# Two sparse attention layers: queries of four pairs made between the layers, transposes one step ahead, edge weights read from PSUM

**Profiler page.** The page is one execution under the profiler, slowest core; times in us unless marked ns, Lnnn a source line. Parts: engine busy times, 40 slices in busy tenths (PEclk is TensorE's granted clock), DMA queues, the critical chain, the costliest instruction groups (busy, mean ns, idle before and its releaser), DMA issues. The chain is left out here.

```text
span 169.3 us, 3666 instructions
## 1 busy us (share of the span) xinstructions
PE 143.1 (85%) x1050; PEld 124.0 (73%) x1050; DVE 123.5 (73%) x582; ACT 97.7 (58%) x285; POOL 126.0 (74%) x211
## 2 busy tenths in 40 slices
PE   1788999988999999997988767599999999694950
PEld 0476888965999999986976655589997898584830
DVE  2069978973885879698797813664889879889792
ACT  3002261496354778777778842445574877756881
POOL 6049888888988888888888428888898888883000
PEclk9999996999999999999999999879999999999997
DMA  5999999733333344535544633333333553534113
GB/s 151 290 330 300 304 351 347 235 93 93 82 93 84 99 145 99 157 87 163 141 112 145 158 126 97 93 93 93 97 95 93 157 151 97 158 105 117 62 66 130
DMA packets 20998, 24.91 MB, mean 147 GB/s; under 512 B 2032, under 2 KB 17904, under 8 KB 20976
## 3 DMA queue, kind: packets, MB, share of 16 engines
q0 software_dynamic: 4608, 12.59, 28.4%
q1 hardware_dynamic: 16368, 12.06, 23.9%
HBM read 20.45 MB, written 4.19 MB: 146 GB/s over the span
## 5 line engine op out<-in xcount | busy, mean ns | idle before, releaser
L358 POOL DMA_INDIRECT xd<-in_x,d_row x32 | 32.1, 1004 | 12.2 <-DVE d_row L669 7.2
L1189 PE MATMUL PS<-WvT,y_sb 128*128 128x256 f32 x128 | 34.9, 396 | 1.7 <-ACT y_sb L518 1.7
L358 POOL DMA_INDIRECT xd<-x_rows,d_row x32 | 31.3, 977 | 5.2 <-issue 5.0
L1069 PE MATMUL PS<-M,xt 128*128 128x256 f32 x128 | 33.0, 403 | 2.5 <-ACT xt L444 2.5
L804 DVE CUSTOM_DVE_ANT_0 prod<-Q,xd,d_none 128x256 f32<-128x256 f32 x64 | 28.6, 480 | 1.3 <-DMA xd<-x_rows,d_row 1.3
L1069 PEld LDWEIGHTS PS<-M,xt 128*128 128x128 f32 x128 | 24.0, 198 | 6.0 <-ACT xt L444 3.2
L353 POOL MEMSET pause<- 128x192 bf16 (+1 forms) x96 | 28.1, 293 | 0.0
L1189 PEld LDWEIGHTS PS<-WvT,y_sb 128*128 128x128 f32 x128 | 21.9, 191 | 4.6 <-ACT y_sb L518 2.2
L866 DVE SCALAR_TENSOR_TENSOR X<-PS,inv,X 128x256 f32<-128x256 f32 x32 | 15.4, 480 | 12.2 <-PE PS L1189 12.0
L1179 PE MATMUL PS<-weight,xo 128*128 128x128 f32 x128 | 22.5, 277 | 0.0
L1177 PE MATMUL PS<-ident,both_rows 128*128 128x128 f32 x64 | 17.9, 279 | 5.1 <-DVE both_rows L845 4.9
(11 more groups left out here) (120 smaller groups left out, 252.7 us busy)
## 6 DMA issues: line engine op xcount, KB each, us to landing
adj_words<-in_adj SPq DMA_DIRECT2D x4, 1024.0 KB, 8.7
x_rows<-X SPq DMA_DIRECT2D x7, 256.0 KB, 2.7
out<-X SPq DMA_DIRECT2D x7, 256.0 KB, 2.4
X<-in_x SPq DMA_DIRECT2D x2, 512.0 KB, 9.2
X<-in_x SPq DMA_DIRECT2D x1, 1024.0 KB
W<-in_L_gnn_Wq SPq DMA_DIRECT2D x2, 256.0 KB
W<-in_L_gnn_Wk SPq DMA_DIRECT2D x2, 256.0 KB
xd<-in_x,d_row POOLq DMA_INDIRECT x32, 3.4
```

The source lines that it names most:

```text
L358: pool.indirect_dma_start(xd[:, t, k, :], None, rows, bass.IndirectOffsetOnAxis(ap=d_row[:, t, k:k + 1], axis=0)).then_inc(d_in[t][k], 16)
L1069: last = nc.tensor.matmul(PS[:, 7, j * D:j * D + D], xt[:, z % 2, j, h, :], M[:, z // PAIRS, h, :], start=(h == 0), stop=(h == H - 1))
L1189: last = nc.tensor.matmul(projected_into(j), y_sb[:, n % 2, j, h, :], WvT[:, layer, h, :], start=(h == 0), stop=(h == H - 1))
```

**Timings so far.**

| what | value |
|---|---|
| median of 3 runs | 176.3 us (171.5 to 180.13) |
| the profiled execution's own time | 171.08 us |
| its span | 169.3 us |
| TensorE matmul busy | 143.1 us (85%) |
| TensorE weight load busy | 124.0 us (73%) |
| VectorE busy | 123.5 us (73%) |
| ScalarE busy | 97.7 us (58%) |
| GpSimd busy | 126.0 us (74%) |
| idle of GpSimd ahead of the first gather of `xo` in layer 1 | 4.8 us |

**Computes.**

```python
for Wq, Wk, Wv in layers:            # two layers, x is 2048 x 256, float32
    q, k, v = x @ Wq.T, x @ Wk.T, x @ Wv.T
    mask = adj.T                     # 2048 x 2048 booleans, each true with probability 0.000976562
    scores = where(mask, q @ k.T, -1e30)
    attn = where(mask, softmax(scores, axis=1), 0.0)
    x = layernorm(x + attn @ v)
```

**Change tried.**

- The queries of pair 3 of layer 0 are made in setup (`SETUP` is 4), in the place of the product that gives `M` of layer 1. That product is made between the layers.
- Between the layers the queries of four pairs of layer 1 are made (before: two; one more was made in step 6 of layer 0 and one in the first step of layer 1). Queries are now made in steps 1 to 4 of each layer only.
- In a step the queries come last, followed by the transposes of the pair of the next step. Before, the transposes came in the middle of the step and the queries of the same pair at its end.
- ScalarE takes the exponent of an edge's score straight from PSUM, where the largest of its query lies, one activation for each tile; VectorE's subtraction `below_top` is gone.
- A slot that nobody fills is added to each query, so that a query without edges has a finite sum and VectorE's comparison in `inverses` is gone.
- Two matmuls are put ahead of the first packing and seven behind it (before: two behind it); their results are not used.
- Layer 1's first-slot gathers made ahead are 12 (before: 10), and the pauses of GpSimd in the first two tiles after them are left out. VectorE makes the first-slot products of two pairs of layer 1, and the test of capacity, between the layers.

```diff
-SETUP = 3
+SETUP = 4
 LIST_AT = (0, 64)
-CONSTS = 11
+CONSTS = 12
 LONG = 512
 FIRST_PAIRS = 3
 FIRST_ROWS = 2 * P * FIRST_PAIRS
-AHEAD = 10
+AHEAD = 12
+EARLY_PAIRS = 2
...
 
             if layer == 0:
-                return SETUP + p if SETUP + p < PAIRS else PAIRS if p == PAIRS - 2 else None
-            return LATE.stop + p if LATE.stop + p < 2 * PAIRS else None
-
-        LATE = range(PAIRS + 1, PAIRS + 3)
+                return SETUP + p - 1 if 0 < p and SETUP + p - 1 < PAIRS else None
+            return LATE.stop + p - 1 if 0 < p and LATE.stop + p - 1 < 2 * PAIRS else None
+
+        LATE = range(PAIRS, PAIRS + 4)
+
+
+        def products_done(n, j):
+
+            if n < PAIRS or n >= PAIRS + EARLY_PAIRS:
+                return 2 * S * n + S * (j + 1)
+            return 2 * S * PAIRS + 2 * EARLY_PAIRS + 2 * (n - PAIRS) + j + 1
 
...
+            pool.memset(slots[:, :, :, SLOTS], NOBODY).then_inc(s["consts"], 1)
...
-                overflow(x1_dram, t)
+                overflow_row(x1_dram, t)
+                if t >= 2:
+                    rest(SHORT)
                 direct_row(x1_dram, t, 1)
-                rest(SHORT)
+                if t >= 2:
+                    rest(SHORT)
...
             own_turned(1)
+            rows_turned(3)
             distances(1)
-            weights(1, 4, M, 2)
-            weights(0, 5, WvT, 3)
-            weights(1, 3, WvT, 4)
+            queries(3)
+            weights(0, 5, WvT, 2)
+            weights(1, 3, WvT, 3)
...
-                act.wait_ge(s["ds_ready"], 2 * n + b)
-                act.activation(prob[:, n % 2, a:b], shifted[:, n % 2, a:b], ACT.Exp, scale=-1.0).then_inc(s["p_ready"], b - a)
+                act.wait_ge(s["me_ready"], 2 * n + b)
+                for j in range(a, b):
+                    act.activation(prob[:, n % 2, j:j + 1], edge_tops(n, p)[:, j:j + 1], ACT.Exp,
+                                   bias=edge_score[:, n % 2, j:j + 1]).then_inc(s["p_ready"], 1)
...
-                    z = turned_for(layer, p)
+                    z, z1 = turned_for(layer, p), turned_for(layer, p + 1)
                     a, b = parts(p)[0]
                     if among(p - 1):
                         summed(layer, p - 1, 0, 2)
                     if among(p - 3) and not last_pair(p):
                         normal(layer, p - 3)
-                    if z is not None:
-                        rows_turned(z)
                     exponents(layer, p, a, b)
...
-                    if z is not None:
-                        queries(z)
                     if layer == 0 and p == 3:
                         own_turned(2)
                     if layer == 0 and p == 5:
                         own_turned(3)
+                    if z is not None:
+                        queries(z)
+                    if z1 is not None:
+                        rows_turned(z1)
                 p = PAIRS - 1
                 summed(layer, p, 0, 1)
...
                 if layer == 0:
+                    rows_turned(LATE.start)
+                    weights(1, 7, M, 4)
                     for z in LATE:
-                        rows_turned(z)
+                        if z + 1 < LATE.stop:
+                            rows_turned(z + 1)
                         queries(z)
...
-                    scalar=0.0, accum_out=neg_e[:, n % 2, j:j + 1]).then_inc(s["e_done"], 1)
+                    out=prod[:, S * 2 + j, :], in0=expanded(n, j), in1=xo[:, t, :], op0=ALU.mult, op1=ALU.add, scale=1.0,
+                    scalar=0.0, accum_out=edge_score[:, n % 2, j:j + 1]).then_inc(s["e_done"], 1)
...
                 dve.tensor_tensor_reduce(
-                    out=prod[:, S * j + k, :], in0=Q[:, t, :], in1=xd[:, t, k, :], op0=ALU.mult, op1=ALU.add, scale=-1.0,
+                    out=prod[:, S * j + (k + n * (n >= PAIRS)) % S, :], in0=Q[:, t, :], in1=xd[:, t, k, :], op0=ALU.mult, op1=ALU.add, scale=-1.0,
                     scalar=d_none[:, t, k:k + 1], accum_out=slots[:, n % 2, j, k:k + 1]).then_inc(s["s_done"], 1)
...
-                dve.tensor_tensor(score_k[:, n % 2, a:b, :], k_hot[:, 2 * p + a:2 * p + b, :],
-                                  neg_e[:, n % 2, a:b, None].to_broadcast([P, b - a, KO]), ALU.mult).then_inc(s["sk_in"], b - a)
+                dve.scalar_tensor_tensor(
+                    out=score_k[:, n % 2, a:b, :], in0=k_hot[:, 2 * p + a:2 * p + b, :], scalar=-1.0,
+                    in1=edge_score[:, n % 2, a:b, None].to_broadcast([P, b - a, KO]), op0=ALU.mult,
+                    op1=ALU.mult).then_inc(s["sk_in"], b - a)
...
-            def below_top(layer, p, a, b):
-
-                n = layer * PAIRS + p
-                dve.wait_ge(s["me_ready"], 2 * n + b)
-                need(dve, "p_ready", 2 * (n - 1))
-                dve.tensor_tensor(shifted[:, n % 2, a:b], neg_e[:, n % 2, a:b], edge_tops(n, p)[:, a:b],
-                                  ALU.subtract).then_inc(s["ds_ready"], b - a)
 
...
-                chain(dve.reciprocal(recip[:, a:b], total[:, 2 * p + a:2 * p + b]))
-                chained()
-                last = chain(dve.scalar_tensor_tensor(
-                    out=inv[:, 2 * p + a:2 * p + b], in0=neg_top[:, n % 2, a:b], scalar=-NO_EDGE / 2, in1=recip[:, a:b],
-                    op0=ALU.is_lt, op1=ALU.mult))
+                last = chain(dve.reciprocal(inv[:, 2 * p + a:2 * p + b], total[:, 2 * p + a:2 * p + b]))
...
+                    early = layer == 1 and p < EARLY_PAIRS
                     edge_product(layer, p, 0)
-                    product(layer, p, 0, 0)
+                    if not early:
+                        product(layer, p, 0, 0)
...
+                if layer == 0:
+                    capacity()
+                    for p in range(EARLY_PAIRS):
+                        product(1, p, 0, 0)
+                        product(1, p, 1, 0)
...
             pe.wait_ge(s["dc"], 1)
+            busy(2)
             pack_part(0)
-            busy(2)
+            busy(7)
             pack_part(1)
...
             own_turns(1)
+            transposes(3)
             offsets(1)
+            queries(3)
             pe.wait_ge(s["w_in"], 64)
-            product(1, 4)
             pe.wait_ge(s["listed"], 1)
...
-                    if z is not None:
-                        transposes(z)
...
                 if layer == 0:
-                    expand(1, 0)
+                    transposes(LATE.start)
+                    pe.wait_ge(s["q_sb"], PAIRS)
+                    product(1, 7)
                     for z in LATE:
-                        transposes(z)
+                        if z + 1 < LATE.stop:
+                            transposes(z + 1)
                         queries(z)
+                        if z == LATE.start + 1:
+                            expand(1, 0)
```

More of the change, by code:

```diff
@@ L42 @@
 SLOTS = S + KO
+NOBODY = -NO_EDGE / 2
 CODES = 2 * KW - S
@@ L136, in edges_and_dense @@
         dist = sb("dist", [P, HT, P])
-        neg_e = sb("neg_e", [P, 2, 2])
+        edge_score = sb("edge_score", [P, 2, 2])
         score_k = sb("score_k", [P, 2, 2, KO])
-        slots = sb("slots", [P, 2, 2, SLOTS])
+        slots = sb("slots", [P, 2, 2, SLOTS + 1])
         neg_top = sb("neg_top", [P, 2, 2])
-        exps = sb("exps", [P, 2, 2, SLOTS])
+        exps = sb("exps", [P, 2, 2, SLOTS + 1])
         total = sb("total", [P, T])
-        recip = sb("recip", [P, 2])
         inv = sb("inv", [P, T])
-        shifted = sb("shifted", [P, 2, 2])
         prob = sb("prob", [P, 2, 2])
@@ L177, in edges_and_dense @@
             dist_ready own_ready own_t_ps own_t_sb l_ps listed over_ready flag m_ps m_sb xt_ps xt_sb q_ps q_sb
-            rested qe_ready e_done s_done sk_in sk_ready masked topped me_ready ds_ready totalled first_in both_in p_ready a_ready
+            rested qe_ready e_done s_done sk_in sk_ready masked topped me_ready totalled first_in both_in p_ready a_ready
             y_ready y_sb_ready o_ready res stats spread logged rooted scaled normed normed_last x1_first x1_stored stored""".split()
@@ L788, in edge_product @@
                     dve.wait_ge(s["qe_ready"], n + 1)
-                    need(dve, "s_done", 4 * n)
+                    need(dve, "s_done", products_done(n, -1))
+                    need(dve, "p_ready", 2 * (n - 1))
                 if layer == 0 and t % HT == 0:
@@ L793, in edge_product @@
                 dve.tensor_tensor_reduce(
-                    out=prod[:, S * 2 + j, :], in0=expanded(n, j), in1=xo[:, t, :], op0=ALU.mult, op1=ALU.add, scale=-1.0,
-                    scalar=0.0, accum_out=neg_e[:, n % 2, j:j + 1]).then_inc(s["e_done"], 1)
+                    out=prod[:, S * 2 + j, :], in0=expanded(n, j), in1=xo[:, t, :], op0=ALU.mult, op1=ALU.add, scale=1.0,
+                    scalar=0.0, accum_out=edge_score[:, n % 2, j:j + 1]).then_inc(s["e_done"], 1)
             def product(layer, p, j, k):
@@ L827, in tops @@
                 dve.wait_ge(s["masked"], 2 * n + b)
```

(30 more changed lines are left out.)

**Predicted.** TensorE was taken to bound steps with queries, a chain also through VectorE those without. Terms -1.8 - 0.8 - 0.5 - 1.5 + 0.8 gave -3.8 us from 176.3: forecast 172.3 us, between 167 and 177.5.

**Outcome.** Slower: a run takes 3.6% more time than it did.

| | before | changed |
|---|---|---|
| median, 10 runs each | 176.55 us (171.5 to 180.13) | 179.45 us (177.75 to 180.76) |
| ratio | | 1.0364, 95% interval 1.028 to 1.0447 |
| span of the profiled execution | 169.3 us | 178.5 us |
| granted clock, mean of that execution | 0.973 | 0.941 |
| TensorE matmul busy | 143.1 us | 152.2 us |

The kernel is slower, on the other side of the forecast of 172.3 us. The ratio compares, for each of the two kernels, the executions that lie within 1.5% of its fastest; by the two medians the changed kernel is 1.6% slower.

A forecast was written before the change was run, and what follows sets the result against it.

The forecast's parts named there:

- the fall to 0.89 between the layers: Granted clock read before the change between the layers, where TensorE idled 2.14 us; used in the term of 0.8 us lost.
- those for setup: Setup and first step: sums about 1.8 us earlier by pair 3's queries, about 0.8 us from the added matmuls.
- the two VectorE operations: Steps without queries: taking them out of the chain gives about 0.25 us in each of six steps, 1.5 us.
- the moved transposes: Within a full step: putting the transposes last brings nothing by itself.
- A group of queries that leaves a step is worth only 0.45 us: Layer steps: about 2.0 us of queries leaving saves only about 0.45 us; layer 0's last such step gives 0.5 us.
- The first sums start 1.8 us earlier: Setup and first step: pair 3's queries made in setup, in the weight product's place, start the sums about 1.8 us earlier.
- The matmuls added in setup give 0.8 us: Setup: added matmuls may bring full speed sooner, but VectorE works there too; a gain of about 0.8 us.
- Between the layers 0.8 us are lost: Between layers: the first scatter waits about 3 us longer, but no query group at low clock follows; 0.8 us lost together.
- The way it could end slower: Layer 1 starts 4 us late on full queries while VectorE and gathers swallow setup's gain: 180 us; slower had chance 0.10.

**Why the prediction was wrong.**

The main cause of the loss is TensorE's clock. In the changed kernel the granted clock fell to 0.50, the lower of its two levels (1.2 GHz in the place of 2.4), in three stretches in which it stayed at 1.00 in the profile of before: from about 48, 89 and 154 us, and at the same steps in a second profile. These three stretches took 1.8, 2.8 and 1.7 us more than before, 6.3 of the 9.2 us between the two profiled spans. The falls at 89 and 154 us came behind idle times of TensorE of 1.78 and 1.77 us, in steps that make no queries; ahead of the fall at 48 us TensorE had been busy without a break since 41.53 us. With unused matmuls in the idle times, the second and third fall were gone and the changed kernel took 175.12 us in the place of 179.35 us, 4.2 us less by the medians of the same rounds and 3.2 us, half of the loss, by the ratios to the kernel before (1.020 and 1.038).

The Trainium skill, in "TensorE: Matmul & The Clock Gate" (The HAM clock gate), says that the clock is gated by how busy TensorE has been recently and has these two levels only. The profiles agree on the levels, with 0.50 and 1.00 in the stretches; the fall at 48 us, behind work without a break, they leave unexplained.

The step that failed: the sum has no term for the clock in the steps of the layers. I had read the fall to 0.89 between the layers and used it there, and took the clock for granted everywhere else. Term 0, measured 6.3 us. In the rest of the profile the changed kernel lost 9.1 - 6.3 = 2.8 us, where the sum has a gain of 3.8 us, so the other terms failed as well, above all those for setup, for the two VectorE operations and for the moved transposes. Point by point:

- *A group of queries that leaves a step is worth only 0.45 us, as full steps are bounded by TensorE.* Right. With the moved queries alone, the step that lost pair 8's queries went from 7.01 to 6.60 us; in the changed kernel it took 6.81 us, as the second exponent below took 0.2 us back. (The two rows that the 7.08 and 6.63 us are taken from do not show the same instruction of their steps; from sums to sums these two steps take 7.01 and 6.80 us.) What was missed is that idle time takes the place of the queries. That time alone did not bring the falls at 48, 89 and 154 us: with the moved queries alone on the kernel before, TensorE was idle for 1.57 us at the end of layer 0, the clock stayed at 1.00 there, and the kernel took 173.98 us where the kernel before took 178.41 us in the same rounds (ratio 0.989, 0.955 to 1.023). Among the kernels that were run, those with falls at 48 or 89 us had both the moved queries and the second exponent.
- *The first sums start 1.8 us earlier behind the last matmuls of the first step.* Right for that step: they started 42.12 - 37.23 = 4.9 us after the matmuls of pair 0's largest scores before, and 41.53 - 38.70 = 2.8 us now. But pair 3's queries and transposes take 0.65 us more in setup than the product whose place they took: from pair 2's queries to these matmuls it is 38.70 - 31.27 = 7.43 us in the place of 37.23 - 30.45 = 6.78. That leaves a gain of 1.4 us.
- *The matmuls added in setup give 0.8 us.* Wrong sign. The seven of them are 14 of TensorE's instructions, and each took 0.22 us, twice what one of 128 columns takes later. This is TensorE's timeline of the changed kernel:

```profile
8.28 3.33 PE L1118 MATMUL PS<-before,ident 128*128 128x128 f32 x14
11.41 1.89 PE L1052 MATMUL PS<-pack,adj_words 128*128 128x8 bf16 x64
13.16 3.76 PE L1029 MATMUL PS<-W 128*128 128x256 f32 x8
```

  and this of the kernel before:

```profile
8.25 1.20 PE L1103 MATMUL PS<-before,ident 128*128 128x128 f32 x4
10.03 1.87 PE L1039 MATMUL PS<-pack,adj_words 128*128 128x8 bf16 x64 [0.58 <-DMA adj_words<-in_adj]
11.76 3.76 PE L1016 MATMUL PS<-W 128*128 128x256 f32 x8
```

  The adjacency was there at 10.03 us, and the packing began at 11.41. The product behind it took the same 3.76 us in this profile and ended 1.4 us later; 0.8 us of that were left when pair 2's queries began (31.27 us in the place of 30.45). With the 1.4 us gained above, the first sums came 0.6 us earlier, where 2.6 us were forecast. Full speed did come sooner in some executions: in the second profile of the changed kernel the same product took 1.97 us, from 13.11 us on. But there the clock was then at half for longer, from 23 to 33 us in the place of 28 to 31, and the first sums came at 42.94 us.
- *Two operations taken from VectorE give 0.25 us in each of six steps.* Wrong: it was lost on ScalarE. Before, the sums in the steps without queries waited for VectorE's `both_rows`; in the changed kernel they wait for ScalarE's `weight`. One exponent over both tiles became two, and they stand ahead of `weight`. ScalarE's timeline, first the changed kernel, then the kernel before:

```profile
152.74 0.39 ACT L520 ACTIVATE prob<-PS,edge_score 128x1 f32<-128x1 f32 x2
153.16 0.69 ACT L525 ACTIVATE weight<-own_t,prob 128x128 f32<-128x128 f32 x2
```

```profile
146.69 0.19 ACT L505 ACTIVATE prob<-shifted 128x2 f32<-128x2 f32 x1
146.91 0.69 ACT L509 ACTIVATE weight<-own_t,prob 128x128 f32<-128x128 f32 x2
```

  and the sums that wait, on TensorE, in the same order:

```profile
153.70 0.30 PE L1193 MATMUL PS<-ident,both_rows 128*128 128x128 f32 x1 [1.77 <-ACT weight L525]
```

```profile
147.46 0.30 PE L1177 MATMUL PS<-ident,both_rows 128*128 128x128 f32 x1 [1.56 <-DVE both_rows L845]
```

  The pair costs 0.39 us where one for both cost 0.19. The Trainium skill, in "VectorE: DVE Perf Modes" (The TRN2 errata), gives an operation of ScalarE a fixed number of cycles per instruction, to which the elements of a partition add. The trace agrees: in the kernel before, exponents of 128x1 and of 128x2 both took 0.19 us. That is 0.2 us in each step in the place of -0.25, and it lengthens TensorE's idle time there from 1.56 to 1.77 us at these sums. In the kernel before this edit alone made 1.014 (1.009 to 1.019) times the time, some 2.4 us, with two falls near the end of layer 1 that the profile of before does not have; its own 0.2 us in some six steps make 1.2 us. Taken out of the changed kernel it left 1.016 (1.011 to 1.021) in one comparison and 1.008 (0.994 to 1.022) in another, where the changed kernel has 1.036 and 1.038, and the falls at 48 and 89 us were gone in both profiles; falls between 150 and 163 us stayed. So a part of the loss hangs on the second exponent. How large it is stays open, as the changed kernel was not timed in these rounds.
- *Between the layers 0.8 us are lost.* Right in kind, but it was twice the size. The first scatter came 3.1 us later after the last sums of layer 0 (16.6 us after them in the place of 13.5), as forecast; of this 1.6 us were left at the first sums of layer 1 (20.18 in the place of 18.59 us). With the queries alone put back the 13.5 us returned, and with the queries moved alone it was 16.6 us, so the queue of four pairs and the product is the cause.
- *Moving the transposes brings nothing.* It cost 1.0 us once. At the end of step 3 they must wait until ScalarE has copied the turned ownership out of the same bank:

```profile
67.27 0.63 PE L1073 MATMUL PS<-ident,X 128*128 128x128 f32 x4 [0.75 <-ACT own_t L478]
```

  Before, they came in the middle of the next step, and the copy was long done. The step took 8.45 us in the place of 7.42, and 7.41 with the queries moved but the transposes left.
- *The way it could end slower: layer 1 starts on a full queue of queries 4 us late, 180 us.* The number came out (179.45 us), the way to it did not. Of the 6.65 us by which layer 1's first sums came later (118.51 in the place of 111.86 us), 1.6 us are from that queue; the rest came before the end of layer 0.
- *The profile of before as the base.* Its 169.3 us were one of the least disturbed executions. By span and mean clock, TensorE was at half clock for 9 us in it, and for 9 to 26 us in its other executions (twice 1 minus the mean clock, times the span); the changed kernel for 18 to 28 us in its executions, and for 8 to 15 us with the short unused matmuls. What the change took away are the executions with few falls. Against a middling execution of before the clock weighs less: in the rounds in which the changed kernel was timed again, the medians of this time are 19 us before and 21 us changed, which is 1 us of the 2.2 us between the medians of 177.2 and 179.35 us.

With span minus half of that time as an estimate for a kernel at full clock (a rough one, since low clock while TensorE has no work costs nothing), before is at 163 to 168 us and the changed kernel at 166 to 168. So even without the clock the forecast gain of 3.8 us was not there; the delays above took it.

Open: why the number of falls in the kernel before varies from one execution to the next; why idle times of the same length had a fall behind them in some kernels and not in others; how the fall at 48 us depends on the small matmuls of `lists` ahead of it (it fell with 2 unused matmuls in the step before and not with 3); and the 1.4 us at the very end, where the last stores finished later in both profiles of the changed kernel (9.2 and 9.3 us after the last sums, against 7.8) but not with the short unused matmuls (7.7). No run shows alone what the gathers made ahead, VectorE's products between the layers and the slot that nobody fills do to the time.

**What to carry to other kernels.**

Work of the bounding engine that is moved out of a step leaves idle time there if the rest of the step's chain doesn't get shorter. Look where that idle time comes to lie and what the clock did behind idle times of like length, and put the clock into the sum as a term of its own, with a range: here idle times of equal length had a fall behind them in one kernel and none in another. An operation taken off one engine is a gain only if what takes its place on the next engine is shorter in the same chain; here the number of instructions counted, and not that of elements. And look at the mean clock and the spread of several executions before the profile of the fastest is taken as the base of a sum.

**What the runs showed of the hardware that I had not expected.**

- The granted clock fell within about 1.4 us after an idle time of 1.78 us that followed one of 1.28 us, in both profiles of the changed kernel, and stayed at 0.50 for some 7 us although TensorE was then almost fully busy (4.85 of 5.00 us from 90 to 95).
- The length of the idle times alone does not tell whether it falls. In the profile of before, two idle times of 1.56 and 1.57 us one after the other had no fall behind them; with the like (1.57 and 1.57 or 1.58 us) it fell in both profiles of the changed kernel with VectorE's subtraction back. Two of 1.77 us had falls behind them when the second exponent alone was put into the kernel before, and two of 1.77 and 1.78 us had none in the changed kernel with the queries back.
- It also fell while TensorE was busy without a break, behind 16 matmuls of 9 columns (46.44 to 48.23 us): the queries behind them took 3.65 us in the place of 1.97.
- A matmul of float32 operands is two of TensorE's instructions: 3 of 256 columns (6 instructions) took 1.5 us at full clock, 7 of 128 columns (14 instructions) 3.3 us in setup.
- From 8 to 17 us matmuls took twice their later time (the product of weights 3.76 us, between the layers 1.89) although the profile has the granted clock at 1.00 there; in setup the durations tell more than that column. In the second profile of the changed kernel and in that with the short unused matmuls, the same product took 1.97 us from 13.1 us on, with the same 1.00 in that column.
